# Four attention-to-convolution layers on one core: output weights, last projections and pair 3's output sums in another order

### What is the reference?

```python
x = L0(x)   # relu q, k (8 channels), v; softmax over all 256 pixels; + x
x = L1(x)   # group norm, 64-channel q, k, v; softmax over 256 pixels; out projection; + x
# L2: attention over 7 hexagonal neighbours, 8 heads of 8
kv = _gather_hex(x)                       # (B,H,W,7,C), zero vectors outside
qh, kh, vh = x @ wq.T + bq, kv @ wk.T + bk, kv @ wv.T + bv
attn = softmax(einsum('bxynd,bxyknd->bxynk', qh, kh) * scale)
x = _layernorm(x + einsum('bxynk,bxyknd->bxynd', attn, vh) @ out_w.T + out_b, g1, beta1)
x = _layernorm(x + relu(x @ w1.T + b1) @ w2.T + b2, g2, beta2)
x = L3(x)   # 1x1 conv, BN, relu; 3x3 conv in 32 groups, BN, relu; 1x1 conv; relu(. + x)
```

### What does the change do?

`prepare2` moves from between the last two transposes to behind the second cast, into bank 5 instead of bank 1; ScalarE's copies of it move behind its second exponential. Pair 3's queries and keys are projected and copied ahead of the first head sums and of pair 2's values; the third head sums come ahead of the last two value projections. `centre_input(0)` moves behind the first cast, `centre_input(1)` behind the second output sums. The first variance comes ahead of the third output sums, and pair 3's output sums ahead of the first feed-forward layer.

```diff
-        PREP2_BANK = bank[1]
+        PREP2_BANK = bank[5]
...
-            prepared2()
             keys_queries2(2)
+            keys_queries2(3)
             values2(2)
-            keys_queries2(3)
             hex_exps(0)
             values2(3)
             hex_exps(1)
+            prepared2()
...
             def prepare2():
                 pe.wait_ge(tables_in["p2"], 16)
-                pe.wait_ge(exp_done, BLK * (NATT - 2))
+                pe.wait_ge(v2_sb, PAIRS)
...
-                if k == 2 and j == 2:
-                    pe.wait_ge(affine_b, FH)
-                    pe.wait_ge(prep2_sb, 1)
...
             transposes(NATT - 2)
-            prepare2()
             project2(1, 2)
             transposes(NATT - 1)
             attend(NATT // 2 - 2)
             attend(NATT // 2 - 1)
             project2(2, 0)
             project2(2, 1)
-            head_sums(0)
             project2(3, 0)
             project2(3, 1)
+            head_sums(0)
             head_sums(1)
+            head_sums(2)
             project2(2, 2)
             project2(3, 2)
...
             def centre_input(gr):
                 if gr:
-                    pe.wait_ge(v2_sb, PAIRS)
+                    pe.wait_ge(affine_b, FH)
...
             def out_sums(j):
+                if j == 0:
+                    pe.wait_ge(prep2_sb, 1)
                 pe.wait_ge(avsum_sb, 2 * j + 2)
...
-            head_sums(2)
-            centre_input(0)
             exp_sums(0)
             head_sums(3)
             cast(0)
-            centre_input(1)
+            centre_input(0)
             exp_sums(1)
             cast(1)
+            prepare2()
             batch_norm_rows()
             cast(2)
             out_sums(0)
             cast(3)
             out_sums(1)
+            centre_input(1)
+            variance(0)
             out_sums(2)
-            variance(0)
             out_single(3)
+            out_sums(3)
             feed_forward1(0, 0)
             feed_forward1(0, 1)
-            out_sums(3)
             variance(1)
             feed_forward2(0)
```

### Where does the old version spend its time?

How to read it: one execution, slowest core, us unless ns; L and a number is a source line. 1 busy time by engine, 2 the same in 40 slices (tenths; PEclk the granted TensorE clock), 3 DMA queues, 4 the chain that set the end, 5 groups by cost and what they waited for, 6 DMA issues and landing times.

```text
span 119.1 us, 2179 instructions
## 1 busy us (share of the span) xinstructions
PE 106.4 (89%) x804; PEld 64.5 (54%) x804; DVE 73.8 (62%) x190; ACT 55.5 (47%) x145; POOL 32.7 (27%) x38
## 2 busy tenths in 40 slices
PE   4989999899999989999998978995879999899970
PEld 1476956586959676785445633572432222267520
DVE  2078999969696778966878999284502342400282
ACT  2248885597979797646060100024065737300220
POOL 8992004444444800000000378943000020200000
PEclk9999999999999999999999998599999999999998
DMA  3980000000000000000000000000000000000004
GB/s 98 275 359 16 0 0 0 6 6 0 0 0 0 0 6 0 0 0 6 0 0 0 3 0 0 0 0 0 6 0 0 0 0 0 0 6 6 0 0 176
DMA packets 1593, 2.88 MB, mean 24 GB/s; under 512 B 176, under 2 KB 1200, under 8 KB 1584
## 3 DMA queue, kind: packets, MB, share of 16 engines
q1 hardware_dynamic: 1152, 2.08, 5.1%
q10 hardware_dynamic: 432, 0.67, 1.6%
HBM read 2.23 MB, written 0.52 MB: 23 GB/s over the span
## 4 chain that ended last, share of the span: by engine, by line
PE 67%; DVE 14%; ACT 9%; issue 7%; ACTq 0%
PE bank L1062 6%; PE bank L890 5%; PE quad L860 5%; PE quad L1132 5%; PE quad L1039 4%; PE duo L1088 3%; PE quad L1101 3%; ACT prob L418 3%; PE bank L1112 3%; PE duo L984 3%; PE duo L1132 3%; DVE nmax L592 2%; PE duo L975 2%; PE duo L933 2%; PE duo L965 2%
## 5 line engine op out<-in xcount | busy, mean ns | idle before, releaser
L418 ACT ACTIVATE prob<-quad,nmax 128x256 f32<-128x256 f32 x32 | 14.9, 471 | 6.6 <-DVE nmax L592 6.1
L860 PE MATMUL quad<-kz,q 128*128 128x256 f32 x64 | 16.4, 383 | 0.4 <-ACT kz L407 0.4
L592 DVE TENSOR_REDUCE nmax<-quad 128x2 f32<-128x512 f32 x16 | 11.0, 690 | 5.1 <-PE quad L860 5.0
L860 PEld LDWEIGHTS quad<-kz,q 128*128 128x128 f32 x64 | 11.5, 190 | 2.2 <-issue 0.6
L509 ACT ACTIVATE sq<-bank,cb 128x512 f32<-128x512 f32 x4 | 2.7, 687 | 20.5 <-PE bank L1062 17.1
L374 POOL TENSOR_TENSOR avsum<-qkprod 128x384 f32<-128x384 f32 x4 | 4.0, 997 | 27.3 <-DVE qkprod L729 27.3
L601 DVE TENSOR_SCALAR probn<-prob,rrec 128x256 f32<-128x256 f32 x32 | 9.9, 350 | 0.6
L1132 PE MATMUL quad<-pads,ctaps 32*32 32x512 f32 x144 | 9.2, 595 | 0.0
L1132 PE MATMUL bank<-pads,ctaps 32*32 32x512 f32 x72 | 9.2, 596 | 0.0
L1132 PE MATMUL duo<-pads,ctaps 32*32 32x512 f32 x72 | 8.8, 593 | 0.0
L890 PE MATMUL bank<-probT,v 128*64 128x256 f32 x56 | 7.6, 392 | 1.0 <-ACT probT L425 1.0
(11 more groups left out here) (171 smaller groups left out, 229.0 us busy)
## 6 DMA issues: line engine op xcount, KB each, us to landing
p<-in_p SPq DMA_DIRECT2D x1, 1010.0 KB, 7.9
xT<-in_xT SPq DMA_DIRECT2D x4, 128.0 KB, 4.4
p<-in_p ACTq DMA_DIRECT2D x1, 448.0 KB, 6.1
out_dram<-xT SPq DMA_DIRECT2D x1, 256.0 KB, 2.1
out_dram<-xT SPq DMA_DIRECT2D x2, 128.0 KB, 1.7
pv<-in_pv ACTq DMA_DIRECT2D x1, 128.0 KB, 3.3
p<-in_p ACTq DMA_DIRECT2D x1, 77.0 KB, 2.9
```

The source lines that it names most:

```text
L418: s.activation(prob[:, n % 3, b, :], S_BANK[n % 3][:, b * TOK:(b + 1) * TOK], ACT.Exp, bias=nmax[:, n, b:b + 1], accum_out=rsum[:, n, b:b ...
L592: v.tensor_reduce(nmax[:, n, :], S_BANK[n % 3].rearrange("p (b m) -> p b m", b=BLK), AX.X, ALU.max, negate=True).then_inc(max_ready, 1)
L860: ins = mm(S_BANK[n % 3][:, b * TOK:(b + 1) * TOK], q[:, b * 128:b * 128 + 128], k, start=True, stop=True)
```

### What were the times without the change?

| | before |
|---|---|
| median of 2 runs | 121.25 us (120.92 to 121.58) |
| profiled execution, its own time | 120.88 us |
| its span | 119.1 us |
| TensorE busy | 106.4 us (89%) |
| VectorE busy | 73.8 us (62%) |
| ScalarE busy | 55.5 us (47%) |
| GpSimd busy | 32.7 us (27%) |
| granted TensorE clock, 59 to 69 us | 1.00 |
| granted TensorE clock, 69 to 80 us | 0.84 |
| granted TensorE clock, 80 to 90 us | 1.00 |
| TensorE busy in those three stretches | 9.49 of 10, 9.86 of 11, 7.38 of 10 us |

### Did it help?

Change in run time: -2.9%.

| | before | after |
|---|---|---|
| median | 121.36 us (10 runs, 120.68 to 123.04) | 117.89 us (11 runs, 116.77 to 118.77) |
| ratio | | 0.9706, 95% interval 0.9657 to 0.9754 |
| profiled execution, its own time | 120.88 us | 116.88 us |
| its span | 119.1 us | 115.1 us |
| granted TensorE clock, 69 to 80 us | 0.84 | 1.00 |

The time fell by 3.5 us and lies inside the range. Executions of one kernel differ here by the clock that TensorE was granted, so medians mix them: of 21 executions of the kernel before with a mean clock on record, four at 1.00 took 119.8 to 120.7 us (mean 120.2), twelve at 0.979 to 0.984 took 120.9 to 121.6, and five at 0.969 or 0.970 took 122.4 to 123.0. Of twelve of the changed kernel six were at 0.997 or more (116.8 to 117.9 us, mean 117.1) and six at 0.985 (118.2 to 118.8).

What follows compares the result with a forecast made beforehand. From 50 to 88 us a relay through TensorE's single queue bounds the kernel; 1.9 - 0.65 + 2.0 = 3.25 us at the old clock dip, 4.65 without, weighted about 4.0: 117.2 us, range 115.8 to 119.4.

Steps and rivals of the forecast that it cites:

- this stage: Waits for first normalised rows and squares: pair 3's output sums cover 2.6 us, less about 0.6 of new waits.
- First stage: Output weights moved away and pair 3's keys and queries earlier: first attention weights and all casts 1.9 us sooner.
- Second stage: After the second cast: returning output weights give back about 0.65 us; 1.4 us more won if the clock keeps up.
- the give-back: After the second cast: 1.77 us of output weights put into 1.12 us of TensorE idle, costing about 0.65 us.
- The clock: First output sums, 69 to 80 us: filled gap keeps clock up, winning 1.4 us; a little likelier than not.
- unchanged dip: Granted clock still averaging 0.84 from 69 to 80 us: gain 3.25 us, against 4.65 us without it.
- The strongest way to slower: Output weights beside batch-norm rows: some 8 us more half clock, costing 4 us, ending at 122.0 us; slower 0.05.

Runs made afterwards that it cites:

- the filled kernel: The kernel before with five extra 128-column identity matmuls, results unused, between the batch-norm rows and the third cast: 119.98 us, ratio 0.9910.

### Why was the prediction right?

- **Main cause, and shown: pair 3's output sums ahead of the first feed-forward layer.** In the kernel before, TensorE stood 1.84 us for the first normalised rows and 0.76 us for the squares of the second half, while 1.5 us of sums that need neither waited behind the layer. With only those sums moved (and the clock held by 1.3 us of matmuls whose results nobody reads, placed in an earlier pause) the time went from 119.98 to 117.27 us; with only them put back behind the layer, the changed kernel rose from a mean of 117.1 us at full clock to between 118.4 and 119.3. The prediction put this stage at 2.0 us net; the swap alone gave 2.7. Inside the whole change taking it out cost 1.4 us at the second variance (84.09 to 85.53): by the traces, the earlier first variance and the late centring input there cover part of the same waits. So the parts overlap: at full clock the rest of the change without these sums is worth about 1.4 us (mean 118.8 against 120.2), but on top of them only about 0.2 (117.1 against 117.27).

- **First stage, mis-sized: 1.9 us forecast, 1.34 measured at the first cast.** The 1.5 us for moving the output weights away came as 1.25 at the last transposes: of the block's 1.77 us, 0.53 went to a wait of pair 1's values for ScalarE, which the block had hidden. The other 0.4 us was to come from pair 3's projections, since VectorE's third key products would no longer wait 0.62 us for ScalarE. That wait did go, but the step that failed is taking it for a part of the chain. In the kernel before, the chain ran over TensorE there without a gap: head sums at 60.24, the first centring input at 61.13, the sums of exponentials at 62.23. From the last transposes to the first cast it is 12.18 us in the kernel before and 12.09 in the changed one. With the old order of the projections alone put back, VectorE waited 0.63 us again, and yet this path took 11.78 us and the kernel 116.5 to 117.0 us at full clock, against 116.8 to 117.9. So the new order cost some 0.3 us. What the path won came, by the traces, from the first centring input, whose 1.10 us had left it, less TensorE's waits for the other engines; the prediction did not count that move.

- **Second stage: the give-back was right in size, not in cause.** The prediction took 0.65 us for putting 1.77 us of weights into a pause of 1.12 us. In the trace the first output sums were not delayed by it: they came 1.47 us sooner, against 1.34 for the first cast. The third cast had waited for VectorE at its start and took 2.18 us (71.75 to 73.93); in the changed kernel it starts only 0.50 us sooner, but takes 1.21, as VectorE's work had moved up with the rest. What gives time back is the second centring input, which must follow the weights: 0.86 us behind the second output sums. The forecast net of weights away and back was 1.5 less 0.65, or 0.85 us. With the weights alone put back ahead of the last transposes the changed kernel took 0.9 us more at full clock (117.7 and 118.2 against 117.1); with weights and centring inputs alone moved, the kernel before won 0.6 to 0.8 us at like clock, and its path from the last transposes to the second variance grew by about 0.5 us (35.07 to 35.55). In the whole change that centring input fills the wait for the first squares.

- **The clock: the size was right, and the odds fit.** The prediction put 1.4 us on half clock in the first output sums and called it a little likelier than not that this would go. Filling TensorE's pause in the kernel before with matmuls whose results nobody reads took 121.34 to 119.98 us, and those sums from 2.86 to 1.49 us. The change held the clock in six of twelve executions: 116.8 to 117.9 us with it, 118.2 to 118.8 without. The kernel before held it in four of 21. Over all kernels with the weights in that pause 14 of 24 executions held it (mean clock 0.997 or more), over those with the pause left open 6 of 25: the block helps, but not surely, and twelve executions would fit other odds too. The sums of the prediction, 3.25 us at an unchanged dip and 4.65 without, compare with 3.1 us at like clock and about 4.3 us from a dipped execution of before (120.9 to 121.6) to an undipped one of after (mean 117.1). That they agree so closely is partly chance: between the filled kernel and the changed one, both at full clock, the first output sums come 1.38 us sooner (73.84 to 72.46) and the second variance 2.68 (86.77 to 84.09), less than the 3.25 of the sum.

- **The strongest way to slower did not come.** Narrow matmuls of weights and batch-norm rows beside each other were to bring 8 us more of half clock. No execution of the changed kernel took more than 118.8 us. With the weights and centring inputs late and nothing else, half clock did come at that place, but for under 4 us (from about 72.5 to 76 us), as in the kernel before (about 73.5 to 77).

What was not run alone: the earlier first variance and the late second centring input without the sums; their share is only read from traces.

### What carries over to other kernels?

Where an in-order engine waits for a result that crosses two other engines, look behind the wait for work that needs neither, and move it ahead: here one line of order was worth more alone (2.7 us) than all the rest of the change without it (about 1.4). A block moved into a pause costs what it drags along (a bank, and so another matmul on the chain). A wait that goes is won only if it lay on the chain, and if no other engine inherits it. Compare executions at like granted clock before giving a part of a change its size.

### What did the runs show of the hardware?

The half clock came without a pause too. With the output weights and centring inputs late and all else old, TensorE ran without a gap from 66 to 80 us. From 68.5 to 71.4 us it ran matmuls of 1 to 128 columns for the weights and batch-norm rows, and yet the granted clock fell behind them (stretch: length, busy us and instructions of PE, PEld, DVE, ACT and POOL, then the granted clock, DMA share and GB/s):

```profile
70.00:72.00 2.00, 2.00 (x22) 1.71 (x24) 1.54 (x5) 0.81 (x5) 1.43 (x3) 1.00 0.00 0
72.00:74.00 2.00, 2.00 (x10) 1.18 (x5) 1.58 (x4) 0.00 (x0) 1.72 (x4) 0.63 0.00 0
74.00:76.00 2.00, 2.00 (x8) 1.19 (x10) 0.77 (x3) 0.00 (x0) 1.92 (x3) 0.51 0.00 0
76.00:78.00 2.00, 2.00 (x14) 1.25 (x7) 1.25 (x4) 0.00 (x0) 0.69 (x2) 1.00 0.00 0
```

A granted clock of about 0.5 is 1.2 of 2.4 GHz. With 128-column identity matmuls in the pause the mean clock stayed at 0.993 or more in all 14 executions of two kernels; with the pause left, or with the weights there, it was a matter of the execution. Why the one kind of matmul kept the clock each time and the other did not was not tested.

The Trainium skill, TensorE: Matmul & The Clock Gate, Part 1 (The HAM clock gate), says that the gate sets the clock by how busy TensorE has lately been, and that where the change of level falls differs from run to run. The spread from execution to execution agrees with the second. If the profile's busy time is taken for "busy", this trace does not agree with the first: it was 2.00 of 2.00 us just before the fall.
